# Moving the diagonal add of the adjacency from VectorE to GpSimd in a four-layer graph network

### What is the reference?

```python
h = relu(layernorm(x)); x = x + L0(h, adj)      # graph conv, then max over neighbours
h = relu(layernorm(x)); x = x + L1(h, adj)      # cosine attention, masked by adj
h = relu(layernorm(x)); x = x + L2(h, adj)
h = relu(layernorm(x)); x = x + L3(h, adj)      # two-head attention, masked by adj

def L2(X, A, W, b):
    A_tilde = A + eye(4096)
    deg = clip(A_tilde.sum(axis=1), 1e-12)
    A_norm = deg[:, None]**-0.5 * A_tilde * deg[None, :]**-0.5
    return relu((A_norm @ X) @ W.T + b)
```

### What does the change do?

GpSimd gets a new semaphore wait behind its last scatter of the cosine layer and then 32 adds of the identity; VectorE raises that semaphore after the cosine layer's last block, and its own 32 adds are gone. TensorE waits for all 32 adds (and still for the split) before the aggregation of L2. The subtraction ahead of L3 stays on VectorE.

```diff
-        LISTED = {... 'rows_flip', 'control'))}
-        MADE = {... 'ids', 'turn_of'))}
+        LISTED = {... 'rows_flip', 'control', 'adj_free'))}
+        MADE = {... 'ids', 'turn_of', 'diagonal'))}
@@ GpSimd, behind the scatters of attended_rows
+            pool.wait_ge(sem("listed"), LISTED["adj_free"])
+            for t in range(T):
+                d = spread(adj8[:, t, :], t)
+                nc.gpsimd.tensor_tensor(d, d, ident[:], ALU.add, saturate=False).then_inc(sem("made"), 1)
             pool.wait_ge(sem("y"), 4 * J)
@@ TensorE, layer 2
             pe.wait_ge(sem("split"), 2)
+            pe.wait_ge(sem("made"), MADE["diagonal"] + T - 1)
             for b in range(T // 2):
@@ VectorE, end of the cosine layer
+            nc.vector.memset(zero_col, 0.0).then_inc(sem("listed"), 1)
             dve.wait_ge(sem("xr_in"), 64)
@@ VectorE, between the norm's front and the features
-            for t in range(T):
-                d = spread(adj8[:, t, :], t)
-                c.up(nc.vector.tensor_tensor(d, d, ident[:], ALU.add, saturate=False))
             dve_features(dve, c, 2, work, gs2)
```

More of the change, by code:

```diff
@@ L103, in sb @@
             return ctx.enter_context(nc.sbuf_tensor(name, shape, dt))
-        LISTED = {x: k + 1 for k, x in enumerate(('member', 'pos', 'lists', 'turns', 'word_id', 'passed', 'flat', 'rows_flip', 'control'))}
-        MADE = {x: k + 1 for k, x in enumerate(('ident', 'key_col', 'tri', 'ids', 'turn_of'))}
+        LISTED = {x: k + 1 for k, x in enumerate(('member', 'pos', 'lists', 'turns', 'word_id', 'passed', 'flat', 'rows_flip', 'control', 'adj_free'))}
+        MADE = {x: k + 1 for k, x in enumerate(('ident', 'key_col', 'tri', 'ids', 'turn_of', 'diagonal'))}
         sems = {}
```

### What does the profiler show before the change?

The page is one execution under the profiler, slowest core; times in us unless marked ns, Lnnn a source line. Parts: engine busy times, 40 slices in busy tenths (PEclk is TensorE's granted clock), DMA queues, the critical chain, the costliest instruction groups (busy, mean ns, idle before and its releaser), DMA issues.

```text
span 2034.7 us, 32161 instructions
## 1 busy us (share of the span) xinstructions
PE 1314.2 (65%) x8485; PEld 862.2 (42%) x8485; DVE 1458.0 (72%) x3624; ACT 680.8 (33%) x1335; POOL 847.8 (42%) x909
## 2 busy tenths in 40 slices
PE   4899962056666666301587676538998795676677
PEld 3566641045555555201464444425554791111121
DVE  5899992389999999623668888584224626899998
ACT  4666600000000000000366777412000205676676
POOL 0000005166665666672055666400000206787765
PEclk9899985555555555555599889858998797889989
DMA  4999911131111111132032222300000203122211
GB/s 126 302 328 322 318 14 47 32 64 43 43 43 40 44 43 43 45 49 77 27 92 45 56 49 57 93 21 1 1 1 1 91 2 20 34 45 53 44 45 42
DMA packets 127400, 144.54 MB, mean 71 GB/s; under 512 B 25106, under 2 KB 110387, under 8 KB 126905
## 3 DMA queue, kind: packets, MB, share of 16 engines
q1 hardware_dynamic: 101472, 93.08, 15.1%
q0 software_dynamic: 25824, 50.18, 11.4%
HBM read 125.52 MB, written 17.66 MB: 70 GB/s over the span
## 4 chain that ended last, share of the span: by engine, by line
PE 28%; DVE 23%; issue 22%; DVEq 9%; DMA 9%; POOL 9%; ACT 1%; SPq 1%; POOLq 0%; ACTq 0%
PE ps L971 8%; PE ps L566 8%; DVEq L1421 3%; PE ps L1122 3%; DVE arena L1756 3%; PE ps L986 3%; DMA arena<-unit_rows,arena 3%; DVE arena L1802 2%; DVE arena L1762 2%; POOL arena L647 2%; DVE ps L1413 2%; DVE arena L1424 2%; POOL sorted_lists L604 1%; POOL small L711 1%; POOL arena L702 1%
## 5 line engine op out<-in xcount | busy, mean ns | idle before, releaser
L1026 PE MATMUL ps<-ident_bf,arena 128*128 128x128 bf16 x2272 | 268.0, 312 | 202.5 <-DVE small L1413 168.4
L626 POOL DMA_INDIRECT arena<-v_table,index_now x320 | 304.1, 950 | 158.5 <-DVE arena L1424 92.0
L1026 PEld LDWEIGHTS ps<-ident_bf,arena 128*128 128x128 bf16 x2272 | 230.9, 146 | 239.9 <-DVE small L1413 205.3
L1147 PE MATMUL ps<-arena 128*65 128x512 f32 x384 | 209.0, 672 | 49.6 <-DVE arena L1762 49.5
L702 POOL DMA_INDIRECT arena<-head_rows,arena x144 | 180.3, 1252 | 130.5 <-DVE arena L1751 80.0
L971 PE MATMUL ps<-arena,adj 128*128 128x385 bf16 x1024 | 211.3, 329 | 9.8 <-DVEq L1204 9.8
L647 POOL DMA_INDIRECT arena<-unit_rows,arena x144 | 139.7, 970 | 124.8 <-DVE arena L1565 47.6
L1245 DVE MAX8 arena<-ps 128x8 f32<-128x512 f32 x256 | 176.5, 690 | 9.2 <-PE ps L986 6.1
L1413 DVE CUSTOM_DVE_ANT_0 ps<-arena,ps,small 128x2048 f32<-128x2048 f32 x71 | 167.2, 2355 | 16.4 <-issue 14.3
L566 PE MATMUL ps<-arena,adj 128*128 128x384 bf16 x1024 | 169.6, 328 | 6.7 <-DVEq L1665 6.7
L1413 DVE CUSTOM_DVE_ANT_0 ps<-arena,ps 128x2048 f32<-128x2048 f32 x71 | 163.0, 2296 | 15.2 <-issue 13.6
(11 more groups left out here) (267 smaller groups left out, 2253.0 us busy)
## 6 DMA issues: line engine op xcount, KB each, us to landing
arena<-adj_t SPq DMA_DIRECT2D x128, 512.0 KB, 5.4
arena<-v_table,index_now POOLq DMA_INDIRECT x320, 2.5
x_rows<-arena SPq DMA_DIRECT2D x2, 2048.0 KB, 11.4
arena<-unit_rows,arena POOLq DMA_INDIRECT x144
arena<-head_rows,arena POOLq DMA_INDIRECT x144
head_rows<-arena SPq DMA_DIRECT2D x1, 2112.0 KB, 6.7
unit_rows<-arena SPq DMA_DIRECT2D x1, 2096.0 KB, 7.0
v_table<-arena POOLq DMA_DIRECT2D x32, 64.0 KB, 4.5
```

The costliest lines, as they stand in the source:

```text
L626: pool.indirect_dma_start(gathered[:, s % SLOTS, :], None, table, bass.IndirectOffsetOnAxis(index_now[:, s:s + 1].bitcast(U32), 0)).then_i ...
L1026: ins = nc.tensor.matmul(ps[:, 4 * half + t // 4, (t % 4) * P:(t % 4 + 1) * P], column[:, tt:tt + 1].to_broadcast([P, P]), ident_bf[:], st ...
L1147: ins = nc.tensor.matmul(ps[0:FH + 1, 4 + b * 2 + h, :], cp[:, t, h, :], work3[w][:, h, :], start=(t == 0), stop=(t == T - 1))
```

### How fast was the old version?

| | |
|---|---|
| time, median of 3 runs | 2041.87 us (2040.35 to 2043.24) |
| the profiled execution's own time, and its span | 2036.47 us, 2034.7 us |
| busy share of the span: PE, DVE, ACT, POOL | 65%, 72%, 33%, 42% |
| last work of VectorE in the cosine layer ends | 1308.76 us |
| VectorE idle until the scattered rows are back | 1308.8 to 1326.47 us |
| front of the norm (statistics, normalizing, transposes) | 1329 to 1354 us |
| granted TensorE clock, 1354 to 1372, 1372 to 1390, 1390 to 1480 us | 0.54, 0.65, 0.98 |
| POOL busy, 1341 to 1560 us | 0 us |

### Faster or slower?

Run time stayed within half a per cent, down by 0.3%.

The changed kernel takes 2036.69 us (median of 10 runs, 2032.05 to 2039.81) against 2043.09 us for the kernel before in the same comparison (10 runs). The ratio is 0.997, with a 95% interval of 0.9962 to 0.9978: 6.1 us faster, between 4.5 and 7.8. A faster kernel was forecast, but the gain is about half of the 12.3 us, and the time lies 0.7 us above the upper bound of 2036.

The account below looks back on a forecast made before the run. VectorE was taken as the bound where the change acts: 13.3 us from an earlier first split, less about 1 us for interference, leaves 12.3; 2041.87 - 12.3 = 2029.6 us, range 2026 to 2036.

Parts of the forecast that it names:

- the 12.3 us: Whole kernel: the forecast gain, 13.3 us from an earlier first split less about 1 us for mutual interference.
- What removing VectorE's adds is worth: Ahead of L2's aggregation: of 17.7 us of adds 13.3 come back, the first split starting at 1358.4 instead of 1371.65.
- How fast GpSimd adds: GpSimd's 32 identity adds: 0.5 to 1.2 us each, so they end between 1329 and 1351 us.
- that TensorE never waits for it: Before L2's aggregation: GpSimd's adds end between 1329 and 1351 us, the aggregation starting only near 1377.2.
- When GpSimd starts: GpSimd's adds start behind the last scatter, at 1312.4 us, leaving 65 us up to 1377.2.
- What GpSimd's adds cost VectorE: VectorE's statistics and normalizing beside GpSimd's adds: about 1 us allowed for getting in each other's way.
- The rival: GpSimd adds of 3 us end at 1408.4, 18 us behind the aggregation's old start; about 2060 us, slower's chance 0.06.

### Why was the prediction half right?

**What removing VectorE's adds is worth: right.** The forecast was 13.3 of the 17.7 us of adds, because the first feature group needs about 4 us on TensorE and ScalarE before VectorE can split it. That latency measured 4.4 us in the changed kernel (1365.25 to 1369.65). From the residual addition to the aggregation the kernel before takes 63.99 us and the kernel with no diagonal adds 50.98 us, 13.0 less; as a whole that kernel took 2023.48 us against 2038.06 us.

**How fast GpSimd adds, and that TensorE never waits for it: right.** One add was estimated at 0.5 to 1.2 us; 32 took 19.88 us, 0.62 each, with one of them held for 3.3 us. They were over at 1346.5 us, 42 us before the aggregation began.

**When GpSimd starts: wrong.** The prediction had the adds start right behind the last scatter. They started 9.0 to 9.7 us later, because GpSimd changes its configuration ahead of its first such add (`MODIFY_POOL_CONFIG` at 1317.7 us, the first add at 1326.6). At the measured speed, adds that start at once end before VectorE reaches the operations that were blocked; a run that moved only the configuration ahead showed that, as told below. A single 128 x 4 add put behind the scatters of the kernel before waited 9.64 us too. The Trainium skill, "GPSIMD Engine Reference", section "Instruction dispatch", says that the first call of a freshly loaded routine pays about 6 us without an instruction in the profile. The traces agree in kind; here the gap was 9.0 to 9.7 us, and 6.80 us in the run in which the read of the residual had been moved ahead.

**What GpSimd's adds cost VectorE: wrong, and this is the step that failed.** The prediction allowed "about 1 us for getting in each other's way". From the residual addition to the aggregation the changed kernel took 57.97 us when it was run again, 7.0 us more than the kernel without adds, and 3.7 us more in its first profile, where the scattered rows came back late. VectorE's two 128x32 float32 operations on the degrees, 0.25 us together before, took 6.91 us in the run again, and ended within 0.1 us of GpSimd's last add; 11 of its adds went by in 6.36 us meanwhile. That wait is the main cause of the missing half of the gain. Two changes show it from both sides. With the degree operations alone moved into VectorE's idle time, and the adds as late as ever, the kernel took 2026.83 us, a ratio of 0.9943 to the kernel before, where the changed kernel run again had 0.9978. With GpSimd's configuration alone moved ahead, so that the same 32 adds ended 3.5 us before the degree operations, it took 2028.53 us, a ratio of 0.9944, and the stretch from the residual addition to the aggregation was back at 51.05 us.

The interference depends on the operation. The statistics took 6.28 to 6.29 us with and without the adds beside them. The residual addition, with two inputs in SBUF, grew from 2.83 to 3.19 us and in turn held one GpSimd add for 3.31 us, which moved the end of the adds back by some 2.5 us (an estimate). The degree operations waited to the end. The Trainium skill, "SBUF — State Buffer", section "Who interferes with whom", says that VectorE and GpSimd share a port pair, that `tensor_scalar` can run in a mode that takes it, and that whichever comes second waits for the other's whole instruction. The traces agree on which operations are hit, and the held GpSimd add agrees too; the length differs, as here VectorE's operation waited through 11 instructions and not one.

**The rival was not what happened.** It was a GpSimd add of 3 us. Had each add taken 3 us, the kernel would have become slower; they came about every 0.54 us, and only the one beside the residual addition took that long. The range was too narrow upward: it covered the speed of the adds, while the loss hung on when they end and on which VectorE operation meets them.

**A side trail.** The profile of the changed kernel showed the scattered rows read 2.5 us later than in the kernel before. That varies from execution to execution. From the last scatter's start to the read it was 6.75 us, where the changed kernel had 4.16 us the second time, the kernel without adds 5.14 us and the kernel before 4.26 us. It also hardly cost time: with the late read VectorE waited 3.64 us at the degree operations, with the early one 6.91 us, and in both until GpSimd was done, 41.7 us ahead of the aggregation.

**What stays open.** Why the degree operations wait for all remaining adds, while the normalizing ones take turns with them; these are also `tensor_scalar`, but 128x128 and with their scalars read from SBUF. Open is also a smaller cost outside this stretch. By the ratios the kernel with the configuration moved ahead (0.9944) and the one with the degree operations moved (0.9943) are both about 3 us slower than the one without adds (0.9928), where the stretch shows 0.1 and 1.6 us. The intervals overlap, but all five runs with the degree operations moved (2025.68 us and more) were slower than all five without adds (2024.89 us and less). And the changed kernel run again (0.9978) is 10 us behind, where it shows 7.0. The single traces can't place the difference: behind the aggregation's start they have 642.4 us without adds and 644.7 to 647.4 us with them, but also 644.2 us in the kernel before.

### What carries over to other kernels?

Work that moves to GpSimd is not off the path merely because its result is needed late; ask which VectorE operations run while it runs. Here statistics passed beside it at full speed while a tiny `tensor_scalar` waited for its last instruction, so let GpSimd finish before such an operation, or put the operation in front. In this kernel 7 to 10 us went by ahead of GpSimd's first elementwise operation behind its scatters. A tiny one placed early, where the engine was idle anyway, took that gap away: that one line brought the gain from 4.5 to 11.4 us.

### What did the runs show of the hardware that was not expected?

- GpSimd's gap ahead of its first two-input add was 9.04, 9.64, 9.51 and 9.70 us with the residual's read issued just before, 6.80 us with that read issued 22 us earlier, and 0.29 us when a tiny add had come long before.
- GpSimd added two inputs with bytes 32 apart at 0.62 us for 128x128 on average, and at 0.54 us while nothing held it (11 overlapping adds in 6.36 us), close to VectorE's 0.56 us on the same view.
- A VectorE `TENSOR_SCALAR` of 128x32 waited 6.4 us and more through 11 GpSimd adds in a row, which kept their rhythm; those of 128x128 took turns with them at about 0.9 us each.
- A VectorE addition of two 128x2560 float32 inputs grew by only 0.3 to 0.4 us beside the adds, but held one GpSimd add for 3.3 us.
